# A perceiver block on one Trainium2 core: grouping the low-part subtractions and their waits, and moving a small subtraction to VectorE

## The chip, the cores and the metric

The kernel runs on one core of a Trainium2 chip. Its time is the device time of one execution in microseconds (us); lower is better. The core's engines each work through their own queue of instructions in order: TensorE (PE, its weight loads listed as PEld), VectorE (DVE), ScalarE (ACT), GpSimd (POOL) and SyncE (SP, which issues the DMAs). They wait for each other through counting semaphores: an instruction adds to a semaphore when it is done, and `wait_ge(s, n)` holds an engine's queue until the semaphore stands at n or more.

## The reference

Three layers with residuals act on x of 256 rows by 512; the change touches only the first, a cross attention over a context of 25088 rows:

```python
def proj(x, W, b):
    y = jnp.einsum('btd,ed->bte', x, W) + b
    return y.reshape(B, -1, H, DK).transpose(0, 2, 1, 3)
q = proj(Q, Wq, bq)          # Q = layernorm(x), 256 x 512
k = proj(K, Wk, bk)          # K = V = ctx_1024, 25088 x 512
v = proj(V, Wv, bv)
scores = jnp.einsum('bhqd,bhkd->bhqk', q, k) / jnp.sqrt(jnp.float32(DK))
attn = jax.nn.softmax(scores, axis=-1)
out = jnp.einsum('bhqk,bhkd->bhqd', attn, v)
```

Behind it come a self attention with a position bias (16 heads) and a mixture of 8 experts with two chosen per row; both use other code.

## The kernel before

**Chunks and steps.** The context is cut into 49 chunks of 512 rows. A main loop `step(c)` runs over c = -1 to 49 on every engine, each engine with its own body of the step. In step c, PE projects chunk c+1 into keys (h = 0) and values (h = 1) and computes scores and the weighted sum of chunk c; ACT and DVE do the softmax of chunk c and the copies out of PSUM for chunk c+1; POOL and ACT prepare the input of chunk c+2. A step has two halves, h = 0 and 1, and four groups g of two heads each.

**Splitting.** Every f32 operand X of a matmul is split into two f16 parts, high = f16(X), made by ACT, and low = X - high. A product takes three matmuls: high-high, low-high, high-low.

**Seven units for eight products.** The projection of a chunk (a 2 by 2 product of blocks, 2 x 256 elements a partition each) is done with seven block products per h, the "units" M1, M5, M6, M2, M7, M3, M4 in PE's order, each 12 matmuls of 256 columns (L1098). Each reads one of seven blocks x of the context: blocks 0, 1, 2 are parts of the chunk `ctx_f` itself, blocks 3 to 6 are sums t1 to t4 in `t_f`, which POOL forms in `ctx_sums` (L350, L351, L353, L355). M1 reads block 0, M5 block 3, M6 block 4, M2 block 1, M7 block 5, M3 block 2, M4 block 6. ACT makes the high parts of the blocks (`ctx_highs`: L452, L455, L457) and POOL the low parts (`ctx_lows`: L367, one instruction of 512 elements a partition for each block, seven in a chunk, in the order 0, 3, 4 in half 0 and 1, 5, 2, 6 in half 1). Every low part adds 1 to `ctx_low`; for h = 0, unit number n of chunk k waits for `ctx_low` to reach 7k + n + 1. The units of h = 1 read the same blocks. Chunk 0's low parts are made by DVE (`first_low`).

**Around the units on PE.** In step c the order is M1, scores of group 0 (L1115), M5, M6, weighted sum of an earlier group (L1133), M2, M7, scores 1, M3, weighted sum, M4; then the same with h = 1 and scores 2 and 3. M6 waits for a copy by ACT (`seed`), M7 for `add_u4` on DVE (L827), M4 for `add_c22`. M1 and M5 of the next h wait until DVE has read two of the blocks out of the banks (`block_lows`: L811, L814, L817).

**Around the softmax.** For a group, DVE takes the maxima (L789) and the running maximum `nmax` (L796), ACT the exponentials (`exps`, L531) into `prob`, then its high part (`p_highs`, L542); DVE makes its low part (`p_lows`, L802); SP turns both by DMA. Once for each half, POOL forms `dmax`, the difference between new and old maximum (`step_max`, L419); ACT makes `alpha` of it (L521), POOL rescales the accumulators with it (`rescale`: L404, L406, L409), and DVE adds the half's sum (L845).

**ACT's order in a half** (from L548 on): copies for the units, `p_highs`, `alphas`, `copy_m5`, `exps` of group 2h, `p_highs`, the high part of block C11, `ctx_highs(c + 2, odd, h)`, the high parts of C22 and C12, `exps` of group 2h + 1. **DVE's:** low part of C21, maxima 2h, `p_lows`, `add_u4`, `add_o`, `p_lows`, `add_c22`, low part of C11, maxima 2h + 1, low parts of C22 and C12. **POOL's:** `ctx_parts(c + 2, odd, h)`, `rescale`, `step_max`.

Of the kernel before, what the change touches and what calls it, by code (L numbers as in the profile page):

```python
# [16 lines left out]
ALU = mybir.AluOpType  # L17
ACT = mybir.ActivationFunctionType
# [53 lines left out]
def layer(nc, x, ctxt, wq, wk, wv, bv, cols, w_in, wg, w1, w2, w3, out):  # L72
    with ExitStack() as ctx:
# [178 lines left out]
        def _(sp):  # L255
# [7 lines left out]
            sp.dma_start(w_f[2][:, :, :], wv).then_inc(wv_loaded, 16)  # L263
            sp.dma_start(w_f[0][:, :, :], wq).then_inc(wq_loaded, 16)
            load_chunk(1, 1)
            sp.wait_ge(ctx_low, UNITS)
            load_chunk(2, 0)

            sp.wait_ge(tisa_out, 1)
# [12 lines left out]
            def step(c, odd):  # L282
                for g in range(NG):
                    if exists(c, 0):
                        turn_p(c, g)
                    if g == 0 and exists(c, 3) and after(c, 0):

                        sp.wait_ge(ctx_low, UNITS * (c + 2))
                        sp.sem_inc(may_load, 1)
                        load_chunk(c + 3, 1 - odd)  # L290
                    if isinstance(c, int) and c == NCH - 2 and g == 0:

                        sp.wait_ge(ctx_low, UNITS * NCH)
# [32 lines left out]
        def _(pool):  # L326
# [15 lines left out]
            def ctx_sums(k, odd):  # L342

                b11, b12 = ctx_f[odd][:, 0:2, 0:QUARTER], ctx_f[odd][:, 0:2, QUARTER:CH]
                b21, b22 = ctx_f[odd][:, 2:4, 0:QUARTER], ctx_f[odd][:, 2:4, QUARTER:CH]
                t1, t2, t3, t4 = (t_f[:, i, :, :] for i in range(4))
                pool.wait_ge(ctx_loaded[odd], 8 * k + (16 - 8 * odd))
                if after(k, -1):
                    pool.wait_ge(ctx_low, UNITS * k)
                pool.tensor_tensor(out=t1, in0=b12, in1=b11, op=ALU.subtract).then_inc(t_sum, 1)  # L350
                pool.tensor_tensor(out=t3, in0=b22, in1=b12, op=ALU.subtract).then_inc(t_sum, 1)  # L351
                pool.wait_ge(t_sum, 4 * k + 1)
                pool.tensor_tensor(out=t2, in0=b22, in1=t1, op=ALU.subtract).then_inc(t_sum, 1)  # L353
                pool.wait_ge(t_sum, 4 * k + 3)
                pool.tensor_tensor(out=t4, in0=t2, in1=b21, op=ALU.subtract).then_inc(t_sum, 1)  # L355

            def ctx_lows(k, odd, blocks):

                high, low = ctx_s[odd]
                sources = (ctx_f[odd][:, 0:2, 0:QUARTER], ctx_f[odd][:, 2:4, 0:QUARTER], ctx_f[odd][:, 2:4, QUARTER:CH],  # L360
                           *(t_f[:, i, :, :] for i in range(4)))
                for n in blocks:
                    if n in (0, 2):
                        pool.wait_ge(ctx_high, 2 * k + 1 + n // 2)
                    if n in (3, 5):
                        pool.wait_ge(t_high, 2 * k + 1 + n // 5)
                    pool.tensor_tensor(out=low[:, n, :, :], in0=sources[n], in1=high[:, n, :, :],  # L367
                                       op=ALU.subtract).then_inc(ctx_low, 1)

            def ctx_parts(k, odd, half):  # L370

                if half == 0:
                    ctx_sums(k, odd)
                    if after(k, -2):
                        pool.wait_ge(unit_done, 2 * UNITS * (k - 1))
                    ctx_lows(k, odd, (0, 3, 4))
                else:
                    ctx_lows(k, odd, (1, 5, 2, 6))

            def weight_sums(m):  # L380

# [30 lines left out]
            def step_max(c, half, odd):

                cols = slice(NB * half, NB * half + NB)
                n = 2 * c + half
                pool.wait_ge(nmax_done, NG * c + 2 * half + 2)
                if after(c, -1):
                    pool.wait_ge(alpha_done, n - 1)
                pool.tensor_tensor(out=dmax[:, cols], in0=nmax[odd][:, cols], in1=nmax[1 - odd][:, cols],  # L419
                                   op=ALU.subtract).then_inc(dmax_done, 1)  # L420

            def step(c, odd):
                for h in range(2):
                    if exists(c, 2):
                        ctx_parts(c + 2, odd, h)
                    if exists(c, -1) and h == 0:
                        rescale(c - 1, 1, 1 - odd)
                    if exists(c, 0) and h == 1:
                        rescale(c, 0, odd)
                    if exists(c, 0):  # L430
                        step_max(c, h, odd)

            ctx_sums(0, 0)
            weight_sums(1)
# [4 lines left out]
        def _(act):  # L439
# [8 lines left out]
            def ctx_highs(k, odd, half):  # L448

                if half == 0:  # L450
                    act.wait_ge(ctx_loaded[odd], 8 * k + (16 - 8 * odd))
                    act.activation(ctx_s[odd][0][:, 0:2, :, :].rearrange("p b t k -> p (b t) k"), ctx_f[odd][:, :, 0:QUARTER],  # L452
                                   ACT.Copy).then_inc(ctx_high, 1)
                else:
                    act.activation(ctx_s[odd][0][:, 2, :, :], ctx_f[odd][:, 2:4, QUARTER:CH], ACT.Copy).then_inc(ctx_high, 1)  # L455
                act.wait_ge(t_sum, 4 * k + 3 + half)
                act.activation(ctx_s[odd][0][:, 3 + 2 * half:5 + 2 * half, :, :], t_f[:, 2 * half:2 * half + 2, :, :],  # L457
                               ACT.Copy).then_inc(t_high, 1)

            def weight_highs(m):  # L460

# [193 lines left out]
        def _(dve):  # L655
# [70 lines left out]
            def first_low(n):  # L726
# [9 lines left out]
                else:  # L736
                    dve.wait_ge(t_high, n)
                    ins = dve.tensor_tensor(low[:, 1 + 2 * n:3 + 2 * n, :, :], t_f[:, 2 * n - 2:2 * n, :, :],
                                            high[:, 1 + 2 * n:3 + 2 * n, :, :], ALU.subtract)
                ins.then_inc(ctx_low, (1, 3, 1, 2)[n])  # L740

            weight_sums(0)
            for n in range(4):
# [89 lines left out]
            def add_c22(k, h):  # L833
# [24 lines left out]
            def step(c, odd):  # L858
                for h in range(2):
# [171 lines left out]
        def _(pe):  # L1031
# [37 lines left out]
            def unit(k, odd, h, m):  # L1069
# [3 lines left out]
                g, first = 2 * k + h, isinstance(k, int) and k == 0  # L1073
                fresh = role in (0, 3) and m in (M1, M5)
                if first and m in (M1, M5, M7, M3):
                    pe.wait_ge(w_split, 4 * h + (M1, M5, M7, M3).index(m) + 1)
                if h == 0:
                    pe.wait_ge(ctx_low, UNITS * k + n + 1)
                if m == M1:
                    if not isinstance(k, int) or g >= 1:  # L1080
                        pe.wait_ge(block_low, 4 * g - 3)
                elif m == M5:
# [216 lines left out]
```

## Time and profile before

| | us |
|---|---|
| time, median of 3 runs | 1673.18 |
| lowest and highest of the 3 | 1671.15, 1673.29 |
| the profiled execution, whole | 1671.15 |
| its span, first to last instruction | 1669.4 |
| PE busy (share of the span) | 1562.9 (94%) |
| DVE busy | 1328.2 (80%) |
| ACT busy | 1269.8 (76%) |
| POOL busy | 823.5 (49%) |

Busy times overlap. Matmuls are pipelined, so PE's busy share does not say how near to its peak it is. The steady part of the main loop runs from about 100 to 1270 us of the span. After it come the last steps of the loop and the two other layers.

### The profile page before, as it was taken

The numbers are of one execution on the slowest core, as the hardware profiler recorded it, in microseconds if no ns is written. First come the engines' busy times: TensorE is split into PE (matmuls) and PEld (weight loads), VectorE is DVE, ScalarE is ACT, GpSimd is POOL, SyncE is SP. The second block draws the span as 40 slices with busy tenths as digits, with TensorE's granted clock in tenths as the row PEclk, the third lists the DMA queues.
The fourth block names the chain that finished last, engine by engine and source line by source line (L and its number), as shares of the span: only waits on it lengthen the run. The fifth ranks groups of instructions, "written<-read, shape, count | busy, mean of one in ns | idle before, by whom it ended". The sixth has DMA issues, their size and how long they took to land.

```text
span 1669.4 us, 47958 instructions
## 1 busy us (share of the span) xinstructions
PE 1562.9 (94%) x17740; PEld 1277.0 (76%) x17740; DVE 1328.2 (80%) x1770; ACT 1269.8 (76%) x3075; POOL 823.5 (49%) x938
## 2 busy tenths in 40 slices
PE   3999999999999999999999999999999497999998
PEld 2788888888888888888888888888887365777776
DVE  7588888888888888888888888888887646767765
ACT  3588888888888888888888888888887444655554
POOL 5465765766667657667666676576663100000000
PEclk9999999999999999999999999999999575999999
DMA  4156445445454454454544544544556550555551
GB/s 170 40 110 143 121 113 133 113 126 132 108 137 126 107 139 116 115 138 107 131 128 111 139 122 110 136 112 123 134 114 159 140 189 1 190 197 212 196 196 43
DMA packets 442402, 216.02 MB, mean 129 GB/s; under 512 B 416736, under 2 KB 422880, under 8 KB 435568
## 3 DMA queue, kind: packets, MB, share of 16 engines
q1 hardware_dynamic: 442064, 215.07, 47.8%
q8 instruction: 34, 0.56, 0.1%
q10 hardware_dynamic: 288, 0.27, 0.1%
q14 instruction: 16, 0.13, 0.0%
HBM read 111.96 MB, written 0.56 MB: 67 GB/s over the span
## 4 chain that ended last, share of the span: by engine, by line
DVE 33%; PE 26%; ACT 20%; issue 18%; DMA 2%; DVEq 1%; POOL 0%; ACTq 0%; SPq 0%
ACT prob L531 14%; DVE cmax L789 11%; PE ps_proj L1233 9%; DVE p_s L802 6%; PE ps_proj L1098 6%; DVE nmax L796 5%; PE ps_o L1256 4%; ACT p_s L542 3%; DVE ps_proj L827 2%; DVE k_s L814 2%; DVE v_s L811 2%; PE ps_s L1115 2%; ACT v_s L507 1%; PE ps_s L1189 1%; PE ps_proj L1169 1%
## 5 line engine op out<-in xcount | busy, mean ns | idle before, releaser
L1098 PE MATMUL ps_proj<-ctx_s,wk_s 128*128 128x256 f16 x4116 | 501.1, 274 | 54.0 <-DVE ps_proj L827 27.6
L1098 PE MATMUL ps_proj<-wv_s,ctx_s 128*128 128x256 f16 x4116 | 489.8, 273 | 0.0
L1098 PEld LDWEIGHTS ps_proj<-ctx_s,wk_s 128*128 128x128 f16 x4116 | 386.5, 98 | 131.4 <-issue 84.8
L1098 PEld LDWEIGHTS ps_proj<-wv_s,ctx_s 128*128 128x128 f16 x4116 | 388.2, 98 | 62.8 <-issue 20.0
L531 ACT ACTIVATE prob<-ps_s,nmax 128x256 f32<-128x256 f32 x784 | 360.3, 473 | 79.1 <-DVE nmax L796 78.8
L367 POOL TENSOR_TENSOR ctx_s<-t_f,ctx_s 128x512 f16<-128x512 f32 x192 | 220.0, 1156 | 356.6 <-ACT ctx_s L457 356.6
L802 DVE SCALAR_TENSOR_TENSOR p_s<-prob,p_s 128x1024 f16<-128x1024 f32 x196 | 291.8, 1489 | 53.3 <-ACT p_s L542 53.3
L789 DVE TENSOR_REDUCE cmax<-ps_s 128x4 f32<-128x1024 f32 x196 | 238.1, 1215 | 7.1 <-PE ps_s L1115 7.1
L542 ACT ACTIVATE p_s<-prob 128x1024 f16<-128x1024 f32 x196 | 209.1, 1067 | 6.6
L367 POOL TENSOR_TENSOR ctx_s<-ctx_f,ctx_s 128x512 f16<-128x512 f32 x144 | 166.8, 1158 | 84.3 <-ACT ctx_s L452 84.3
L1233 PE MATMUL ps_proj<-x_s,wsp 128*128 128x256 f16 x1536 | 179.9, 274 | 4.2 <-issue 3.2
L1133 PE MATMUL ps_o<-v_s,pt_s 128*128 128x64 f16 x4704 | 172.2, 194 | 11.7 <-DMA pt_s<-p_s 11.7
L811 DVE TENSOR_TENSOR v_s<-ps_proj,v_s 128x512 f16<-128x512 f32 x196 | 129.7, 681 | 63.7 <-ACT v_s L507 63.6
L1133 PEld LDWEIGHTS ps_o<-v_s,pt_s 128*128 128x128 f16 x4704 | 166.0, 99 | 18.3 <-DMA pt_s<-p_s 13.5
L1233 PEld LDWEIGHTS ps_proj<-x_s,wsp 128*128 128x128 f16 x1536 | 151.0, 98 | 36.3 <-issue 3.5
L1115 PE MATMUL ps_s<-k_s,q_s 64*128 64x256 f16 x2352 | 163.7, 272 | 12.2 <-ACT prob L531 7.1
L531 ACT ACTIVATION_READ_ACCUMULATOR prob<-ps_s,nmax 128x1 f32 x784 | 160.9, 205 | 0.0
L1115 PEld LDWEIGHTS ps_s<-k_s,q_s 64*128 64x128 f16 x2352 | 99.1, 94 | 65.9 <-ACT prob L531 34.4
L507 ACT ACTIVATE v_s<-ps_proj 128x512 f16<-128x512 f32 x196 | 116.5, 595 | 40.7 <-PE ps_proj L1098 39.3
L817 DVE TENSOR_TENSOR k_s<-ps_proj,k_s 128x512 f16<-128x512 f32 x147 | 96.4, 681 | 62.2 <-ACT k_s L512 62.2
L907 DVE SCALAR_TENSOR_TENSOR wsp<-wst,wsp 128x1024 f16<-128x1024 f32 x96 | 114.6, 1222 | 31.0 <-ACT wsp L597 31.0
L796 DVE SCALAR_TENSOR_TENSOR nmax<-cmax,nmax 128x4 f32<-128x4 f32 x196 | 114.1, 582 | 10.4
(155 smaller groups left out, 1831.8 us busy)
## 6 DMA issues: line engine op xcount, KB each, us to landing
ctx_f<-ctxt_dram SPq DMA_DIRECT2D x49, 1024.0 KB, 5.2
wst<-w_dram SPq DMA_DIRECT2D x96, 512.0 KB, 4.7
pt_s<-p_s SPq DMA_TRANSPOSE x392, 2.7
w_in_sb<-w_in_dram SPq DMA_DIRECT2D x1, 3072.0 KB, 11.2
tisa<-tisa_scores SPq DMA_DIRECT2D x3, 1024.0 KB, 13.8
w_f<-wk_dram SPq DMA_DIRECT2D x1, 1024.0 KB, 7.7
w_f<-wv_dram SPq DMA_DIRECT2D x1, 1024.0 KB, 11.6
w_f<-wq_dram SPq DMA_DIRECT2D x1, 1024.0 KB, 13.3
```

Of the source, the lines that this page charges most:

```text
L367: pool.tensor_tensor(out=low[:, n, :, :], in0=sources[n], in1=high[:, n, :, :], op=ALU.subtract).then_inc(ctx_low, 1)
L507: ins = act.activation(out_v(0, odd, i, j), ps, ACT.Copy)
L531: ins = act.activation(prob[:, g % 2, (2 * b + r) * HC:(2 * b + r + 1) * HC], ps_s[:, b, r * HC:(r + 1) * HC], ACT.Exp, bias=nmax[odd][:, ...
L542: act.activation(p_s[:, g % 2, 0, :], prob[:, g % 2, :], ACT.Copy, scale=P_SCALE).then_inc(p_high, 1)
L789: dve.tensor_reduce(cmax[:, g % 2, :], ps_s[:, :, :].rearrange("p b (r k) -> p (b r) k", r=2), AX, ALU.max).then_inc(cmax_done, 1)
L796: dve.scalar_tensor_tensor(out=nmax[odd][:, 4 * g:4 * g + 4], in0=cmax[:, g % 2, :], scalar=-LOGIT_SCALE, in1=nmax[1 - odd][:, 4 * g:4 * g ...
L802: dve.scalar_tensor_tensor(out=p_s[:, g % 2, 1, :], in0=prob[:, g % 2, :], scalar=P_SCALE, in1=p_s[:, g % 2, 0, :], op0=ALU.mult, op1=ALU. ...
L811: ins = dve.tensor_tensor(out_v(1, odd, i, j), ps, out_v(0, odd, i, j), ALU.subtract)
L1098: ins = pe.matmul(ps_proj[:, bank(h, role), sub * QUARTER:(sub + 1) * QUARTER], lhsT, rhs, start=(fresh and sub == 0 and t == 0 and i == 0 ...
L1115: ins = pe.matmul(ps_s[:, head, r * HC:(r + 1) * HC], q_s[a][rows, g, r * P:(r + 1) * P], k_s[odd][b][rows, g, r * HC:(r + 1) * HC], start ...
L1133: ins = pe.matmul(ps_o[:, vg // 2, col:col + DK], pt_s[:, vg, a, 4 * head + tile, :], v_s[vodd][b][:, tile, u * DK:(u + 1) * DK], start=(i ...
L1233: ins = pe.matmul(ps_proj[:, u % 2, m * T:(m + 1) * T], wsp[a][:, (u // 2) % 2, m, col:col + P], x_s[b][:, t, :], start=(t == 0 and k == 0 ...
```

## The change

POOL makes the low parts in four instructions instead of seven: blocks 0 and 1 as one of 1024 elements in half 0, and in half 1 block 2 (512), blocks 3 and 4 (1024), blocks 5 and 6 (1024). ACT's two copies of t_f, of 1024 elements each, one of which stood in each half, now both stand in half 1 behind the copy of block 2. PE no longer waits for each block's low part; for every chunk but the first, M1 of h = 0 waits once, for all four low instructions of its chunk (`ctx_low` at 4(k + 1)). `step_max` moves from POOL, where it stood last in a half, to DVE, behind maxima 2h + 1 and ahead of the low parts of C22 and C12. SP's waits on `ctx_low` are counted in fours.

```diff
         def _(pool):
...
                 pool.wait_ge(ctx_loaded[odd], 8 * k + (16 - 8 * odd))
                 if after(k, -1):
-                    pool.wait_ge(ctx_low, UNITS * k)
+                    pool.wait_ge(ctx_low, DT * k)
...
-            def ctx_lows(k, odd, blocks):
+            def ctx_parts(k, odd, half):
 
                 high, low = ctx_s[odd]
-                sources = (ctx_f[odd][:, 0:2, 0:QUARTER], ctx_f[odd][:, 2:4, 0:QUARTER], ctx_f[odd][:, 2:4, QUARTER:CH],
-                           *(t_f[:, i, :, :] for i in range(4)))
-                for n in blocks:
-                    if n in (0, 2):
-                        pool.wait_ge(ctx_high, 2 * k + 1 + n // 2)
-                    if n in (3, 5):
-                        pool.wait_ge(t_high, 2 * k + 1 + n // 5)
-                    pool.tensor_tensor(out=low[:, n, :, :], in0=sources[n], in1=high[:, n, :, :],
-                                       op=ALU.subtract).then_inc(ctx_low, 1)
-
-            def ctx_parts(k, odd, half):
-
                 if half == 0:
                     ctx_sums(k, odd)
+
                     if after(k, -2):
                         pool.wait_ge(unit_done, 2 * UNITS * (k - 1))
-                    ctx_lows(k, odd, (0, 3, 4))
+                    pool.wait_ge(t_sum, 4 * k + 4)
+                    pool.wait_ge(ctx_high, 2 * k + 1)
+                    pool.tensor_tensor(out=low[:, 0:2, :, :].rearrange("p b t k -> p (b t) k"),
+                                       in0=ctx_f[odd][:, :, 0:QUARTER],
+                                       in1=high[:, 0:2, :, :].rearrange("p b t k -> p (b t) k"),
+                                       op=ALU.subtract).then_inc(ctx_low, 1)
                 else:
-                    ctx_lows(k, odd, (1, 5, 2, 6))
+                    pool.wait_ge(ctx_high, 2 * k + 2)
+                    pool.tensor_tensor(out=low[:, 2, :, :], in0=ctx_f[odd][:, 2:4, QUARTER:CH], in1=high[:, 2, :, :],
+                                       op=ALU.subtract).then_inc(ctx_low, 1)
+                    for n in range(2):
+                        pool.wait_ge(t_high, 2 * k + n + 1)
+                        pool.tensor_tensor(out=low[:, 3 + 2 * n:5 + 2 * n, :, :], in0=t_f[:, 2 * n:2 * n + 2, :, :],
+                                           in1=high[:, 3 + 2 * n:5 + 2 * n, :, :], op=ALU.subtract).then_inc(ctx_low, 1)
...
-                    if exists(c, 0):
-                        step_max(c, h, odd)
...
         def _(act):
...
                 else:
                     act.activation(ctx_s[odd][0][:, 2, :, :], ctx_f[odd][:, 2:4, QUARTER:CH], ACT.Copy).then_inc(ctx_high, 1)
-                act.wait_ge(t_sum, 4 * k + 3 + half)
-                act.activation(ctx_s[odd][0][:, 3 + 2 * half:5 + 2 * half, :, :], t_f[:, 2 * half:2 * half + 2, :, :],
-                               ACT.Copy).then_inc(t_high, 1)
+                    for n in range(2):
+                        act.wait_ge(t_sum, 4 * k + 3 + n)
+                        act.activation(ctx_s[odd][0][:, 3 + 2 * n:5 + 2 * n, :, :], t_f[:, 2 * n:2 * n + 2, :, :],
+                                       ACT.Copy).then_inc(t_high, 1)
...
         def _(dve):
...
+            def step_max(c, half, odd):
+
+                cols = slice(NB * half, NB * half + NB)
+                n = 2 * c + half
+                dve.wait_ge(nmax_done, NG * c + 2 * half + 2)
+                if after(c, -1):
+                    dve.wait_ge(alpha_done, n - 1)
+                dve.tensor_tensor(dmax[:, cols], nmax[odd][:, cols], nmax[1 - odd][:, cols], ALU.subtract).then_inc(dmax_done, 1)
...
                     if exists(c, 0):
                         maxima(c, 2 * h + 1, odd)
+                        step_max(c, h, odd)
...
         def _(pe):
...
                 if first and m in (M1, M5, M7, M3):
-                    pe.wait_ge(w_split, 4 * h + (M1, M5, M7, M3).index(m) + 1)
-                if h == 0:
-                    pe.wait_ge(ctx_low, UNITS * k + n + 1)
+                    part = (M1, M5, M7, M3).index(m) + 1
+                    pe.wait_ge(w_split, 4 * h + part)
+                    if h == 0:
+                        pe.wait_ge(ctx_low, part)
                 if m == M1:
+                    if h == 0 and not first:
+                        pe.wait_ge(ctx_low, DT * (k + 1))
```

DT is 4 and UNITS is 7.

## Rows read from the trace of the kernel before

**Rows 1.** Busy us (instructions) of PE, PEld, DVE, ACT, POOL; TensorE clock; DMA share; GB/s.

```profile
100.00:400.00 300.00, 292.09 (x3675) 245.02 (x3674) 254.63 (x329) 257.88 (x657) 194.24 (x224) 1.00 0.52 125
```

**Rows 2.** Timeline, chunks 2 and 48: POOL's last low part, PE's next M1.

```profile
90.84 1.16 POOL L367 TENSOR_TENSOR ctx_s<-t_f,ctx_s 128x512 f16<-128x512 f32 x1
...
91.60 1.30 PEld L1098 LDWEIGHTS ps_proj<-ctx_s,wk_s 128*128 128x128 f16 x12
...
1266.30 1.16 POOL L367 TENSOR_TENSOR ctx_s<-t_f,ctx_s 128x512 f16<-128x512 f32 x1
...
1267.06 1.30 PEld L1098 LDWEIGHTS ps_proj<-ctx_s,wk_s 128*128 128x128 f16 x12
```

**Rows 3.** Timeline from 800 us, PE's weight loads: M1, scores, M7.

```profile
807.06 1.30 PEld L1098 LDWEIGHTS ps_proj<-ctx_s,wk_s 128*128 128x128 f16 x12
...
808.57 0.55 PEld L1115 LDWEIGHTS ps_s<-k_s,q_s 64*128 64x128 f16 x12 [0.21 <-ACT prob L531]
...
814.70 1.22 PEld L1098 LDWEIGHTS ps_proj<-ctx_s,wk_s 128*128 128x128 f16 x12 [0.85 <-issue]
```

**Rows 4.** Who waited for whom, PE, 100 to 1300 us: total, times, longest.

```profile
PE ps_proj L1098 <- DVE ps_proj L827: 27.1, 45, 0.6
```

**Rows 5.** The page, part 5: POOL's low parts of the t_f blocks.

```profile
L367 POOL TENSOR_TENSOR ctx_s<-t_f,ctx_s 128x512 f16<-128x512 f32 x192 | 220.0, 1156 | 356.6 <-ACT ctx_s L457 356.6
```

**Rows 6.** Timeline from 800 us, ACT, in half 1 of the step.

```profile
802.52 0.62 ACT L455 ACTIVATE ctx_s<-ctx_f 128x512 f16<-128x512 f32 x1
803.04 1.05 ACT L457 ACTIVATE ctx_s<-t_f 128x1024 f16<-128x1024 f32 x1
...
805.35 0.60 ACT L507 ACTIVATE v_s<-ps_proj 128x512 f16<-128x512 f32 x1 [0.72 <-PE ps_proj L1098]
...
806.48 0.47 ACT L531 ACTIVATE prob<-ps_s,nmax 128x256 f32<-128x256 f32 x1 [0.53 <-DVE nmax L796]
```

**Rows 7.** Timeline from 800 us, POOL, across the boundary of two steps.

```profile
804.16 1.16 POOL L367 TENSOR_TENSOR ctx_s<-t_f,ctx_s 128x512 f16<-128x512 f32 x1 [7.34 <-ACT ctx_s L457]
...
806.39 1.16 POOL L367 TENSOR_TENSOR ctx_s<-t_f,ctx_s 128x512 f16<-128x512 f32 x1
...
807.50 0.21 POOL L404 TENSOR_TENSOR l_acc<-l_acc,alpha 128x8 f32<-128x8 f32 x1
...
808.82 0.21 POOL L419 TENSOR_TENSOR dmax<-nmax 128x8 f32<-128x8 f32 x1
...
808.98 1.28 POOL L350 TENSOR_TENSOR t_f<-ctx_f 128x512 f32<-128x512 f32 x1
...
811.44 1.27 POOL L353 TENSOR_TENSOR t_f<-ctx_f,t_f 128x512 f32<-128x512 f32 x1
...
812.79 2.14 POOL L355 TENSOR_TENSOR t_f<-t_f,ctx_f 128x512 f32<-128x512 f32 x1
```

**Rows 8.** Timeline from 800 us, DVE, over the same boundary and the next half.

```profile
802.17 1.23 DVE L802 SCALAR_TENSOR_TENSOR p_s<-prob,p_s 128x1024 f16<-128x1024 f32 x1 [0.93 <-ACT p_s L542]
...
805.76 0.69 DVE L796 SCALAR_TENSOR_TENSOR nmax<-cmax,nmax 128x4 f32<-128x4 f32 x1
...
806.37 1.27 DVE L811 TENSOR_TENSOR v_s<-ps_proj,v_s 128x512 f16<-128x512 f32 x2
...
810.88 0.63 DVE L796 SCALAR_TENSOR_TENSOR nmax<-cmax,nmax 128x4 f32<-128x4 f32 x1
811.43 2.37 DVE L802 SCALAR_TENSOR_TENSOR p_s<-prob,p_s 128x1024 f16<-128x1024 f32 x1
...
813.72 0.87 DVE L827 SCALAR_TENSOR_TENSOR ps_proj<-ps_proj,bk_d,m_f 128x256 f32<-128x256 f32 x2
...
824.13 0.16 DVE L796 SCALAR_TENSOR_TENSOR nmax<-cmax,nmax 128x4 f32<-128x4 f32 x1
```

**Rows 9.** Timeline of the start, ACT and DVE.

```profile
17.17 1.06 ACT L457 ACTIVATE ctx_s<-t_f 128x1024 f16<-128x1024 f32 x1 [4.70 <-POOL t_f L353]
...
19.21 1.58 DVE L722 SCALAR_TENSOR_TENSOR wk_s<-sum_f,wk_s 128x1024 f16<-128x1024 f32 x1 [3.19 <-ACT wk_s L473]
```

More of the change, by code:

```diff
@@ L265, in _ @@
             load_chunk(1, 1)
-            sp.wait_ge(ctx_low, UNITS)
+            sp.wait_ge(ctx_low, DT)
             load_chunk(2, 0)
@@ L286, in step @@
                     if g == 0 and exists(c, 3) and after(c, 0):
-                        sp.wait_ge(ctx_low, UNITS * (c + 2))
+                        sp.wait_ge(ctx_low, DT * (c + 2))
                         sp.sem_inc(may_load, 1)
@@ L291, in step @@
                     if isinstance(c, int) and c == NCH - 2 and g == 0:
-                        sp.wait_ge(ctx_low, UNITS * NCH)
+                        sp.wait_ge(ctx_low, DT * NCH)
                         sp.dma_start(w_in_sb[:, :, :], w_in).then_inc(w_in_loaded, 16)
@@ L410, in rescale @@
                                    op=ALU.add).then_inc(scaled, 1)
[L412 to L420, printed above, removed]
             def step(c, odd):
@@ L739, in first_low @@
                                             high[:, 1 + 2 * n:3 + 2 * n, :, :], ALU.subtract)
-                ins.then_inc(ctx_low, (1, 3, 1, 2)[n])
+                ins.then_inc(ctx_low, 1)
             weight_sums(0)
```

## The prediction

> **What bounds the kernel now.** I read first the busy time by stage: in the 300 us from 100 to 400 PE is busy 292 us, POOL 194, and the clock stands at 1.00 of its upper level [rows 1]. So the loop is paced by PE's queue, and POOL has room. Then the timeline of PE and POOL where two steps meet. The load of M1 starts at 91.60 for chunk 2 and at 1267.06 for chunk 48 [rows 2]: 46 steps in 1175.46 us, 25.55 us each, so one boundary (at 807 us) stands for all. PE's own gaps in a step are 0.21 us seams around the scores and one longer one, 0.85 us ahead of M7 of h = 0 [rows 3], put down in the list of waits to DVE's L827, 45 times 0.6 us [rows 4].
>
> The reader should now see how close POOL is. M1 of chunk 2 starts at 91.60, and the last of POOL's seven low parts of that same chunk runs from 90.84 to 92.00; for chunk 48 it is 1267.06 against 1266.30 to 1267.46, at the boundary in between 807.06 against 806.39 to 807.55 [rows 2, 3, 7]. The seven come in the order in which the units read them, so M1 needs only the first. POOL is idle 356.6 us in all ahead of half 1's low parts, behind ACT's copy of t_f [rows 5]: POOL isn't short of time, it is late because ACT's copy is late.
>
> **The change: the wait of M1.** It now needs the whole chunk. I rebuild when that is ready, with M1's old start at 807.06 as the zero. ACT's place does not move up: its copy of block 2 starts at 802.52 and ends at 803.14, behind which the first t_f copy ends at 804.09 and a second, at the same pitch of about 1.0, near 805.1 [rows 6]. POOL's three instructions can start at 803.14 plus 0.07 (the lag from 804.09 to 804.16 [rows 7]). But DVE's `p_lows` runs until 803.40, and a DVE instruction on two SBUF tensors and a POOL instruction don't overlap here: `nmax` takes 0.16 us with POOL idle and 0.63 or 0.69 with POOL busy, ending just as a POOL instruction ends; `p_lows` takes 2.37 us instead of 1.23 when POOL's L353 got in first, and POOL's L355 then takes 2.14 against 1.28 [rows 7, 8]. So POOL starts at about 803.35.
>
> The length of a 1024-element subtraction is not in the trace. From 512 elements (1156 ns [rows 5]) and 8 elements (0.21 us [rows 7]) comes 1.88 ns an element, so 2.12 us, or 2.08 from start to start; two of the old ones take 2.23 (806.39 to 807.50 is 1.11 each). I take 2.08 and keep 2.23 as the upper bound. Block 2 then ends at 804.46, blocks 3 and 4 at 806.54, blocks 5 and 6 at 808.65 as they show; 0.11 us later PE loads (as from `add_u4`'s end at 814.59 to 814.70 [rows 3, 8]). M1 starts at 808.8 instead of 807.06: 1.75 us a step. Bounds: 2.05 with the longer instructions; from below 0.6, which is what waiting for the last low part would cost even at its old end (807.55 + 0.11 - 807.06).
>
> The Trainium skill ("GPSIMD Engine Reference", section 3.1) gives 4497 ns for a two-input `tensor_tensor` of 2048 f32 elements. An estimate from it is 2.25 us for 1024, by which the step would lose about 2.05 us instead of 1.75.
>
> The stall comes back each step, since it is a cycle: M1 delayed delays M2 of h = 1, behind which ACT's C11 and `ctx_highs` stand, and they give POOL the next chunk. It falls on chunks 2 to 48, 47 times; chunk 1 is ready long before PE is done with the start.
>
> **What the stall gives back.** It gives DVE and ACT time, and POOL's sums come earlier seen from M1. Before, low parts' end (807.50) to t1 is 1.48 us with `step_max` in between (0.16); without it 1.32. L353 starts 4.38 after M1 (811.44 - 807.06); after, 0.15 before M1 + 1.32 + 2.46 for two sums = 3.65. That matters because of the chain behind the 0.85 us gap: `nmax` (810.88) waits for POOL's second sum, `p_lows` (811.43) then for L353, and `add_u4` follows at 813.72, behind which M7 starts [rows 3, 7, 8]. Maxima depend on the scores, 1.51 us after M1 as before, so `nmax` is asked for at about 3.65 to 3.8, and `p_lows` is through at about 6.3 instead of 6.74. M7 gains 0.45 us of the 0.64 that exceed a seam. Bounds: 0.64 and, if L353 slips in ahead of `nmax` and L355 ahead of `p_lows`, a loss of 0.8. Net: 1.75 - 0.45 = 1.3 a step, times 47 = 61 us.
>
> **ACT's order.** Half 1 has 1.05 us more ahead of C22, C12 and `exps` of group 3. There ACT was idle 0.72 and 0.53 [rows 6], 1.25 in all, which covers it; without that cover it would be 1.05 a step, but PE then waits for POOL anyway. Half 0 gets 1.05 less, in front of a wait for `nmax`: nothing gained.
>
> **`step_max` on DVE.** Alone it is 0.16 us like `nmax`. In half 1 it comes behind `nmax` just as POOL starts blocks 5 and 6, so it can wait 2.1 us and hold the C22 and C12 lows behind it (806.37 to 807.64 before [rows 8]) until 808.8 to 810.0. M5 needs C22, 2.27 us after M1 (1.51 to the scores, 0.55 of their loads, a seam of 0.21 [rows 3]), at 811.1; `seed` needs C12 at 810.1. Both just hold; with PE at its old pace they wouldn't, and it would cost up to 1 us. So 0, upper bound 0.3. `alpha` and `rescale` get `dmax` no later than they need it.
>
> **PE's removed waits, POOL's fewer instructions, SP.** Six waits on `ctx_low` go from PE; units that had none (h = 1) have the same seams, so 0. POOL saves three times 0.2 us and `step_max`, into its idle time. SP's load waits for a chunk's low parts that are over a step old: 0.
>
> **Start.** Chunk 0's first t_f copy waits 4.70 us for POOL at 17.17, and the weights' copies behind it keep DVE idle 3.19 us at 19.21 [rows 9]. Now the weights' copies go first. Chunk 0's low parts on DVE, and all that waits for them, come 2.4 us sooner (bounds 0 and 3.19).
>
> **Sum.** 1671.15 (the profiled execution, 2.0 under the median) + 61 - 2.4 = 1729.8; set against the median, 1731.8.
>
> **Rivals.**
> - *Stall without the gain* (POOL at 2.23 us an instruction, or the gap ahead of M7 stays): 1.75 to 2.05 a step, 1753 to 1767. For it: L353 and `nmax` meet within 0.1 us. Chance 0.2.
> - *Phases fall badly*: POOL gets ahead of both `nmax` and `p_lows`, M7 is 0.8 later: 1.75 + 0.8 = 2.55 a step, 1791. Against it: L355 must wait for L353's own semaphore, which let DVE in before [rows 7, 8]. The Trainium skill ("GPSIMD Engine Reference", section 8) says that POOL shares SBUF interfaces with VectorE instructions on two SBUF inputs, and the trace agrees by `nmax`'s 0.16 and 0.69. Chance 0.07.
> - *POOL nearly keeps up*: the copies or subtractions run shorter, the stall is 0.6 to 1.2. Net 0.15 to 0.75 a step, 1678 to 1706. Chance 0.1.
> - *Faster*: POOL is done by M1's old start, and the 0.64 ahead of M7 goes: 46 x 0.64 = 29, 2.4 at the start: 1642. It decides from the point where ACT's block 2 copy ends 1.75 us earlier. Against it: ACT is fed by PE and runs back to back there. Chance 0.04.
> - *The stall doesn't happen or is hidden*, all else equal: 1671 to 1675. POOL's last low part ends after M1's start already today, so this is nearly excluded. Chance 0.03.
>
> **How the numbers follow.** The forecast, 1712 to 1750 (1.0 to 1.65 net a step), has 0.56. The range of 8 in 10 reaches from there over the stall without the gain: 1710 to 1768. Faster by over 0.2% 0.04, within 0.2% 0.03, slower 0.93; 0.2% (3.3 us) is about what this kernel's measurement tells from no change.
>
> **What would show it.** Right: a step of 26.6 to 27.2 us; PE waiting 1.5 to 2 us ahead of M1, h = 0, put down to POOL's L367 form of 1024 elements, 47 times; that form at 2.1 us; the gap ahead of M7 near 0.4; the first low parts on DVE 2.4 us sooner. Wrong: a step near 25.5, or the wait ahead of M1 under 1 us, or the gap ahead of M7 grown. What would make me wrong is above all the order in which POOL and DVE get at SBUF, which I read off single cases.

## The result and the profile after

| | before | after |
|---|---|---|
| median, us (runs) | 1672.55 (4) | 1713.85 (4) |
| lowest and highest | 1671.15, 1673.29 | 1710.52, 1716.00 |
| profiled execution, whole | 1671.15 | 1712.28 |
| its span | 1669.4 | 1710.6 |

The ratio is 1.0246 with an interval of 1.0225 to 1.0268: 41 us slower, where 59 were forecast.

The busy time of 100 to 400 us, columns as in [rows 1], in the changed kernel:

```profile
100.00:400.00 300.00, 282.74 (x3540) 235.36 (x3538) 268.83 (x342) 249.69 (x634) 179.72 (x159) 1.00 0.51 122
```

PE fell from 292 us to 283 at the same clock, and DVE rose from 255 to 269 with its work hardly grown. PE's weight loads of M1 for chunks 2 and 48, as in [rows 2]:

```profile
92.87 1.21 PEld L1099 LDWEIGHTS ps_proj<-ctx_s,wk_s 128*128 128x128 f16 x12 [1.52 <-POOL ctx_s L376]
...
1309.01 1.21 PEld L1099 LDWEIGHTS ps_proj<-ctx_s,wk_s 128*128 128x128 f16 x12 [1.51 <-POOL ctx_s L376]
```

46 steps in 1216.14 us are 26.44 each, against 25.55: 0.88 a step, 40.7 us in all, and so nearly the whole loss. The loads between, around the boundary nearest to 807 us and the next one, answer to [rows 3]:

```profile
807.41 1.21 PEld L1099 LDWEIGHTS ps_proj<-ctx_s,wk_s 128*128 128x128 f16 x12 [1.69 <-issue]
...
812.89 2.57 PEld L1099 LDWEIGHTS ps_proj<-ctx_s,wk_s 128*128 128x128 f16 x24
...
814.26 1.21 PEld L1099 LDWEIGHTS ps_proj<-ctx_s,wk_s 128*128 128x128 f16 x12
...
833.87 1.21 PEld L1099 LDWEIGHTS ps_proj<-ctx_s,wk_s 128*128 128x128 f16 x12 [1.67 <-issue]
...
839.35 1.22 PEld L1099 LDWEIGHTS ps_proj<-ctx_s,wk_s 128*128 128x128 f16 x12
840.73 1.21 PEld L1099 LDWEIGHTS ps_proj<-ctx_s,wk_s 128*128 128x128 f16 x12 [0.16 <-DVE ps_proj L815]
```

Ahead of M1 stands a new gap. Ahead of M7 the old one of 0.85 has shrunk to 0.15 or 0.16: it is printed at 840.73, and lies inside the x24, where M2 is through at 814.11; the line at 814.26 is M7 alone, from a view that starts behind M2. M1's own loads, which start from a standstill now, take 1.21 us instead of 1.30. Added up over the 46 steps: +76.1 us ahead of M1 (1.66 each, 1.51 to 1.70, where 0.01 stood before), 39.2 down to 7.1 ahead of M7, -4.3 in M1's loads and -0.6 in M7's, 27.4 up to 29.2 ahead of the scores of h = 1. That makes +40.9 against 40.7.

The list of waits, 100 to 1330 us (total, times, longest), names the releasers, as [rows 4] did:

```profile
POOL ctx_s L372 <- ACT ctx_s L442: 358.0, 46, 8.4
...
PE ps_proj L1099 <- POOL ctx_s L376: 63.9, 46, 1.4
...
PEld ps_proj L1099 <- DVE ps_proj L815: 4.1, 26, 0.2
```

POOL is still idle for 358 us ahead of half 1's low parts [rows 5]. The page's groups of the three operations whose price was in question (busy, mean ns of one):

```profile
L372 POOL TENSOR_TENSOR ctx_s<-ctx_f,ctx_s 128x512 f16<-128x512 f32 x48 | 57.3, 1193 | 380.1 <-ACT ctx_s L442 380.1
...
L376 POOL TENSOR_TENSOR ctx_s<-t_f,ctx_s 128x1024 f16<-128x1024 f32 x96 | 202.0, 2123 | 0.0
...
L834 DVE TENSOR_TENSOR dmax<-nmax 128x8 f32<-128x8 f32 x98 | 143.3, 1462 | 3.4
```

POOL's timeline over the boundary, as in [rows 7]:

```profile
801.88 1.20 POOL L372 TENSOR_TENSOR ctx_s<-ctx_f,ctx_s 128x512 f16<-128x512 f32 x1 [7.74 <-ACT ctx_s L442]
803.04 4.21 POOL L376 TENSOR_TENSOR ctx_s<-t_f,ctx_s 128x1024 f16<-128x1024 f32 x2
...
808.53 1.26 POOL L349 TENSOR_TENSOR t_f<-ctx_f 128x512 f32<-128x512 f32 x1
...
810.99 1.27 POOL L352 TENSOR_TENSOR t_f<-ctx_f,t_f 128x512 f32<-128x512 f32 x1
812.33 2.21 POOL L354 TENSOR_TENSOR t_f<-t_f,ctx_f 128x512 f32<-128x512 f32 x1
```

And DVE's, as in [rows 8]:

```profile
805.22 2.05 DVE L834 TENSOR_TENSOR dmax<-nmax 128x8 f32<-128x8 f32 x1
...
811.05 1.23 DVE L784 SCALAR_TENSOR_TENSOR nmax<-cmax,nmax 128x4 f32<-128x4 f32 x1
812.20 1.21 DVE L790 SCALAR_TENSOR_TENSOR p_s<-prob,p_s 128x1024 f16<-128x1024 f32 x1
813.33 0.87 DVE L815 SCALAR_TENSOR_TENSOR ps_proj<-ps_proj,bk_d,m_f 128x256 f32<-128x256 f32 x2
```

`nmax` now waits out L352 whole (1.23 instead of 0.63), and `p_lows` then gets in ahead of L354 and takes 1.21 instead of 2.37. So `p_lows` is through 6.00 us after M1 (813.41 - 807.41), against 6.74 before.

ACT makes its two copies of t_f back to back, and in half 0 `dmax` waits too:

```profile
801.71 1.99 ACT L445 ACTIVATE ctx_s<-t_f 128x1024 f16<-128x1024 f32 x2
...
819.43 1.06 DVE L834 TENSOR_TENSOR dmax<-nmax 128x8 f32<-128x8 f32 x1
```

### The profile page after: what moved, and what is told of

Its sections match the earlier page's. It is cut to its first block, busy times and chain, and to the rows that moved or that the text cites. A ratio compares the mean times of both kernels' runs of the same rounds, so it can differ in the third digit from the quotient of the medians.

```text
span 1710.6 us, 47409 instructions
## 1 busy us (share of the span) xinstructions
PE 1566.7 (92%) x17740; PEld 1273.3 (74%) x17740; DVE 1420.7 (83%) x1868; ACT 1272.2 (74%) x3075; POOL 792.5 (46%) x696
## 4 chain that ended last, share of the span: by engine, by line
PE 32%; ACT 21%; DVE 19%; issue 15%; POOL 11%; DMA 1%; ACTq 0%; DVEq 0%; SPq 0%; POOLq 0%
ACT prob L519 14%; PE ps_proj L1099 10%; PE ps_proj L1234 9%; POOL ctx_s L376 8%; DVE cmax L777 8%; PE ps_o L1257 4%; DVE nmax L784 4%; PE ps_s L1116 4%; ACT p_s L530 3%; POOL ctx_s L372 3%; DVE k_s L802 2%; DVE ps_proj L825 2%; ACT ctx_s L442 2%; PE ps_s L1190 1%; PE ps_proj L1170 1%
## 5 line engine op out<-in xcount | busy, mean ns | idle before, releaser
L1099 PEld LDWEIGHTS ps_proj<-ctx_s,wk_s 128*128 128x128 f16 x4116 | 382.3, 98 | 175.9 <-issue 99.9
L1099 PEld LDWEIGHTS ps_proj<-wv_s,ctx_s 128*128 128x128 f16 x4116 | 388.2, 98 | 62.8 <-issue 19.4
L790 DVE SCALAR_TENSOR_TENSOR p_s<-prob,p_s 128x1024 f16<-128x1024 f32 x196 | 243.7, 1243 | 80.7 <-ACT p_s L530 80.7
L372 POOL TENSOR_TENSOR ctx_s<-ctx_f,ctx_s 128x512 f16<-128x512 f32 x48 | 57.3, 1193 | 380.1 <-ACT ctx_s L442 380.1
L376 POOL TENSOR_TENSOR ctx_s<-t_f,ctx_s 128x1024 f16<-128x1024 f32 x96 | 202.0, 2123 | 0.0
L1134 PEld LDWEIGHTS ps_o<-v_s,pt_s 128*128 128x128 f16 x4704 | 166.1, 99 | 15.2 <-DMA pt_s<-p_s 10.7
L366 POOL TENSOR_TENSOR ctx_s<-ctx_f,ctx_s 128x1024 f16<-128x1024 f32 x48 | 102.1, 2127 | 134.0 <-ACT ctx_s L439 134.0
L834 DVE TENSOR_TENSOR dmax<-nmax 128x8 f32<-128x8 f32 x98 | 143.3, 1462 | 3.4
L799 DVE TENSOR_TENSOR v_s<-ps_proj,v_s 128x512 f16<-128x512 f32 x196 | 125.4, 678 | 3.0 <-ACT v_s L495 3.0
L784 DVE SCALAR_TENSOR_TENSOR nmax<-cmax,nmax 128x4 f32<-128x4 f32 x196 | 106.2, 542 | 10.4
## 6 DMA issues: line engine op xcount, KB each, us to landing
tisa<-tisa_scores SPq DMA_DIRECT2D x3, 1024.0 KB, 14.5
w_f<-wv_dram SPq DMA_DIRECT2D x1, 1024.0 KB, 11.5
```

Source lines behind the costliest of these rows:

```text
L376: pool.tensor_tensor(out=low[:, 3 + 2 * n:5 + 2 * n, :, :], in0=t_f[:, 2 * n:2 * n + 2, :, :], in1=high[:, 3 + 2 * n:5 + 2 * n, :, :], op= ...
L784: dve.scalar_tensor_tensor(out=nmax[odd][:, 4 * g:4 * g + 4], in0=cmax[:, g % 2, :], scalar=-LOGIT_SCALE, in1=nmax[1 - odd][:, 4 * g:4 * g ...
L790: dve.scalar_tensor_tensor(out=p_s[:, g % 2, 1, :], in0=prob[:, g % 2, :], scalar=P_SCALE, in1=p_s[:, g % 2, 0, :], op0=ALU.mult, op1=ALU. ...
L799: ins = dve.tensor_tensor(out_v(1, odd, i, j), ps, out_v(0, odd, i, j), ALU.subtract)
L834: dve.tensor_tensor(dmax[:, cols], nmax[odd][:, cols], nmax[1 - odd][:, cols], ALU.subtract).then_inc(dmax_done, 1)
L1099: ins = pe.matmul(ps_proj[:, bank(h, role), sub * QUARTER:(sub + 1) * QUARTER], lhsT, rhs, start=(fresh and sub == 0 and t == 0 and i == 0 ...
```

## The experiments

Each ratio is to the kernel before on the same chip, with its interval. "Step" is the mean from M1 of chunk 2 to M1 of chunk 48.

**e1_wait_only: the wait alone.** The kernel before, in which M1 of h = 0 waits for the whole chunk.

```diff
-                if h == 0:
-                    pe.wait_ge(ctx_low, UNITS * k + n + 1)
+                if first and h == 0:
+                    pe.wait_ge(ctx_low, n + 1)
                 if m == M1:
+                    if h == 0 and not first:
+                        pe.wait_ge(ctx_low, UNITS * (k + 1))
```

> The kernel before with one thing changed: M1 of h = 0 waits for all seven low parts of its chunk, in the old order and sizes. Theory (the place of the work, not the grouped wait alone, makes the stall): the last low part ends 0.49 us after M1's old start, so M1 starts about 0.6 us late, and part of that comes back ahead of M7, where 0.85 us are open: net 0 to 0.6 us a step, 1671 to 1700. Rival (the grouped wait itself is the whole cost): the full 0.88 us a step that the changed kernel lost, about 1713.

Measured: 1669.83, ratio 0.9989 (0.9978 to 1.0000), step 25.54, a little below the expected range. The stall is there, 0.64 us ahead of M1, and costs nothing: ahead of M7 0.26 is left of the 0.85.

**e2_fine_waits: the change without the single wait.** Each unit waits again only for the instruction that makes its block.

```diff
+                if h == 0 and not first and m in (M1, M5, M7):
+                    pe.wait_ge(ctx_low, DT * k + {M1: 1, M5: 3, M7: 4}[m])
                 if m == M1:
-                    if h == 0 and not first:
-                        pe.wait_ge(ctx_low, DT * (k + 1))
```

> The changed kernel, but PE waits for each low instruction where its block is first used: M1 for the first, M5 for the third, M7 for the fourth. Theory (the one wait at M1 meets POOL's late end): the 1.68 us ahead of M1 go, since blocks 3 and 4 are ready before M5; but dmax on DVE now holds the low parts of C22 and C12 back against M5 and the seed, which costs up to 1 us a step: 1671 to 1700. Rival (POOL's or DVE's work, not the wait, sets the step): stays near 1713.

Measured: 1709.85, ratio 1.0222 (1.0205 to 1.0240), step 26.34. A miss, and the most telling run. The timeline of PE's loads, M1 and M7:

```profile
803.44 1.30 PEld L1099 LDWEIGHTS ps_proj<-ctx_s,wk_s 128*128 128x128 f16 x12
...
811.97 1.22 PEld L1099 LDWEIGHTS ps_proj<-ctx_s,wk_s 128*128 128x128 f16 x12 [1.66 <-issue]
```

The timeline of POOL's sums:

```profile
806.25 1.27 POOL L349 TENSOR_TENSOR t_f<-ctx_f 128x512 f32<-128x512 f32 x1
...
808.70 1.27 POOL L352 TENSOR_TENSOR t_f<-ctx_f,t_f 128x512 f32<-128x512 f32 x1
```

And of DVE's `p_lows`:

```profile
808.69 2.37 DVE L790 SCALAR_TENSOR_TENSOR p_s<-prob,p_s 128x1024 f16<-128x1024 f32 x1
```

M1 has no gap, and M7 has one of 1.66. POOL's lateness didn't go with the wait. Its first sum starts 2.81 us after M1 (before: 1.92), `p_lows` stands behind L352, and M7 behind `p_lows`. The same 1.7 us a step is lost at another unit.

**e3_pair_early: the order alone taken back.** The changed kernel, single wait and 1024-element forms kept; ACT's copy and POOL's low parts of blocks 3 and 4 stand in half 0 again.

```diff
-                    for n in range(2):
-                        pool.wait_ge(t_high, 2 * k + n + 1)
-                        pool.tensor_tensor(out=low[:, 3 + 2 * n:5 + 2 * n, :, :], ...
+                n = half
+                pool.wait_ge(t_high, 2 * k + n + 1)
+                pool.tensor_tensor(out=low[:, 3 + 2 * n:5 + 2 * n, :, :], ...
...
-                    for n in range(2):
-                        act.wait_ge(t_sum, 4 * k + 3 + n)
+                act.wait_ge(t_sum, 4 * k + 3 + half)
```

> The changed kernel with its single wait at M1 kept, but ACT's first t_f copy and POOL's low parts of blocks 3 and 4 back in half 0. Theory (the late place of the first pair makes the stall): POOL is done about 0.5 us before M1 wants to start, the stall goes, POOL's sums come some 0.9 us earlier than before and DVE reaches add_u4 in time, so M7's gap goes too: a step of 24.7 to 25.2 us, 1632 to 1655. Rival (a single wait for the chunk always costs): a step of 26 us or more, 1690 or more.

Measured: 1638.40, ratio 0.9795 (0.9779 to 0.9811), step 24.87. As expected, and faster than the kernel before. The timeline of POOL's last low parts and its next sum:

```profile
810.69 2.12 POOL L376 TENSOR_TENSOR ctx_s<-t_f,ctx_s 128x1024 f16<-128x1024 f32 x1
...
814.10 1.26 POOL L349 TENSOR_TENSOR t_f<-ctx_f 128x512 f32<-128x512 f32 x1
```

The timeline of PE's loads, M1 and M7:

```profile
813.09 1.30 PEld L1098 LDWEIGHTS ps_proj<-ctx_s,wk_s 128*128 128x128 f16 x12
...
818.91 2.53 PEld L1098 LDWEIGHTS ps_proj<-ctx_s,wk_s 128*128 128x128 f16 x24
```

The low parts end 0.28 us ahead of M1's load, so the single wait holds nothing, and M7 follows M2 without a gap.

**e4_max_on_pool.** The changed kernel with `step_max` back at the end of POOL's half.

```diff
         def _(pool):
...
+                    if exists(c, 0):
+                        step_max(c, h, odd)
...
         def _(dve):
...
                         maxima(c, 2 * h + 1, odd)
-                        step_max(c, h, odd)
```

> The changed kernel with step_max back on POOL, at its old place. Theory (on DVE it waits 1 to 2 us for POOL but holds nobody that PE needs): within 0.3 us a step of the changed kernel, 1700 to 1722. Rival (step_max on DVE is what costs): back by over 0.5 us a step, below 1690.

Measured: 1708.22, ratio 1.0218 (1.0201 to 1.0235), step 26.33, gap ahead of M1 1.67 on average, of M7 0.26. The scores of h = 1 lose their waits over a seam (19.4 us in all instead of 29.2); the gap ahead of M7 takes 4.7 us more (11.8 instead of 7.1).

**e7_seven_lows: the change ungrouped.** The changed kernel with each 1024-element subtraction as two of 512, in the same places; the edit for half 1 is shown, the one for half 0 is alike.

```diff
-                        pool.tensor_tensor(out=low[:, 3 + 2 * n:5 + 2 * n, :, :], ...
+                        for b in range(2 * n, 2 * n + 2):
+                            ins = pool.tensor_tensor(out=low[:, 3 + b, :, :], in0=t_f[:, b, :, :], ...
+                        ins.then_inc(ctx_low, 1)
```

> The changed kernel with each subtraction of 1024 elements done as two of 512, order, places and wait as they are. Theory (the stall ahead of M1 is the length of POOL's pass behind ACT's copies): two of 512 take 2.23 us against 2.08, so the stall grows by 0.3 us a step, some 10 to 15 us in all, 1721 to 1730. Rival (long instructions hurt DVE by holding the shared access to SBUF): faster than the changed kernel by over 5 us, below 1708.

Measured: 1728.34, ratio 1.0333 (1.0315 to 1.0350), step 26.80, gap ahead of M1 1.98 (1.95 on average). In these places grouping by itself is a gain of 0.37 us a step.

**e6_early_pool.** e3 and e4 together: grouped, old order of the pairs, `step_max` on POOL.

> The run with the first pair back in half 0 (1638.40 us), and step_max back on POOL too. Theory: step_max costs nothing that PE needs on either engine, within 0.25 us a step: 1627 to 1650. Rival (it is needed on DVE so that POOL's sums start 0.16 us earlier and let DVE's nmax in): slower by over 12 us, above 1650.

Measured: 1628.34, ratio 0.9739 (0.9723 to 0.9755), step 24.61. PE's loads show only the seams of 0.21 in the steady part. Against e3, which differs in `step_max` alone, that is 10 us or 0.26 a step, and all of it lies ahead of the scores of group 0 (21.4 us over 46 steps in e3, 9.7 here), as at the boundary near 813 us in e3:

```profile
814.85 0.55 PEld L1115 LDWEIGHTS ps_s<-k_s,q_s 64*128 64x128 f16 x12 [0.45 <-ACT prob L518]
```

So with POOL's order early, `step_max` on DVE does cost PE time, though the time is inside the expected range.

**e10_fine_u4_first and e9_u4_first: M7's work ahead of `p_lows`.** DVE forms `add_u4` of h = 0 before `p_lows`, in e2's kernel (e10) and in the kernel before (e9).

```diff
+                    if exists(c, 1) and h == 0:
+                        add_u4(c + 1, h)
                     pc, pg = back(c, 2 * h, 1)
                     if exists(pc, 0):
                         p_lows(pc, pg)
-                    if exists(c, 1):
+                    if exists(c, 1) and h == 1:
                         add_u4(c + 1, h)
```

> The run with the waits per block (1709.85 us), and on DVE add_u4 of h = 0 ahead of the low part of the probabilities instead of behind it. There the stall went from M1 (0) to M7 (1.66 us), behind add_u4. Theory (POOL's late end shifts its sums, DVE's p_lows waits for one of them, and add_u4 stands behind p_lows): add_u4 now runs right after M6, M7's gap goes, and some of it comes back later in the step, as p_lows is 0.9 us later: 25.0 to 25.8 us a step, 1645 to 1685. Rival (add_u4 itself or what it reads is late): M7 still waits over 1 us, 1700 or more.

> The kernel before with the same swap on DVE alone. Theory: its 0.85 us ahead of M7 are due to p_lows waiting for POOL's third sum, so they go; less is kept as p_lows and all behind it are later: 0.2 to 0.8 us a step, 1635 to 1663. Rival (the order of POOL and DVE has no part in the gap): no change, 1669 to 1676.

Measured: e10 1666.49, ratio 0.9969 (0.9957 to 0.9982), step 25.40; e9 1690.36, ratio 1.0109 (1.0092 to 1.0126), step 25.89. M7's gap is gone in both, which shows that M7 had been late because `add_u4` stood behind `p_lows`. In e9 that didn't make the kernel faster but slower, against the forecast. DVE's timeline in e9:

```profile
824.59 0.88 DVE L827 SCALAR_TENSOR_TENSOR ps_proj<-ps_proj,bk_d,m_f 128x256 f32<-128x256 f32 x2 [0.76 <-PE ps_proj L1100]
825.38 2.09 DVE L802 SCALAR_TENSOR_TENSOR p_s<-prob,p_s 128x1024 f16<-128x1024 f32 x1
```

POOL's:

```profile
825.12 1.27 POOL L355 TENSOR_TENSOR t_f<-t_f,ctx_f 128x512 f32<-128x512 f32 x1
```

And who waited for whom on PE, 100 to 1330 us:

```profile
PEld ps_s L1117 <- ACT prob L531: 58.7, 91, 3.5
...
PEld ps_o L1135 <- DMA pt_s<-p_s: 37.0, 49, 3.0
```

DVE now idles 0.76 us for PE and then meets L355, so `p_lows` ends 8.09 us after M1 (827.47 - 819.38) instead of 6.74, and the weighted sum and the scores wait in M7's place (in the kernel before these two waits come to 0.6 and 26.2 us up to 1250).

**e8_max_on_dve.** The kernel before with `step_max` moved to DVE as in the change.

> The kernel before with step_max moved to DVE alone. Theory: it waits for POOL's instruction in hand, up to 1.1 us, ahead of the low parts of C22 and C12, which nearly holds the seed and M5; POOL's sums come 0.16 us earlier: 1660 to 1680. Rival (the move was a gain that the other parts covered): below 1660.

Measured: 1665.33, ratio 0.9957 (0.9940 to 0.9973), step 25.39. This part of the change alone is a small gain: POOL's sums start 0.16 us sooner after M1, and the gap ahead of M7 is 0.69.

**e12_order_only: one swap in the kernel before.** POOL does block 2 ahead of block 5, which waits for ACT's later copy. Seven low parts, fine waits; PE's counts follow the new order, as do DVE's for chunk 0 (not shown).

```diff
-                    ctx_lows(k, odd, (1, 5, 2, 6))
+                    ctx_lows(k, odd, (1, 2, 5, 6))
...
-                    pe.wait_ge(ctx_low, UNITS * k + n + 1)
+                    pe.wait_ge(ctx_low, UNITS * k + (1, 2, 3, 4, 6, 7, 7)[n])
```

> The kernel before with POOL's half 1 in the order 1, 2, 5, 6 instead of 1, 5, 2, 6, all seven instructions and the waits per block kept (counts adapted). Block 2 no longer waits behind block 5 for ACT's t_f copy, so POOL ends about 1.1 us earlier in the step and its sums with it. Theory (POOL's end sets how DVE and POOL meet): DVE gets to add_u4 earlier, M7's gap goes as in the two runs with the first pair early: a step of 24.6 to 25.1 us, 1628 to 1652. Rival (the grouping into four instructions brings those runs' gain): no change, 1668 to 1676.

Measured: 1635.26, ratio 0.9790 (0.9773 to 0.9807), step 24.76. As expected. POOL's timeline:

```profile
805.94 1.20 POOL L367 TENSOR_TENSOR ctx_s<-ctx_f,ctx_s 128x512 f16<-128x512 f32 x1 [5.28 <-ACT ctx_s L455]
807.09 2.26 POOL L367 TENSOR_TENSOR ctx_s<-t_f,ctx_s 128x512 f16<-128x512 f32 x2
...
810.80 1.27 POOL L350 TENSOR_TENSOR t_f<-ctx_f 128x512 f32<-128x512 f32 x1
```

Its M1 starts at 809.77, so the first sum starts 1.03 us after M1 instead of 1.92, and M7 has no gap. The 1.2 us that block 2 takes now lie where POOL had waited for ACT.

**e11_late_wv_sums: the start.** The changed kernel; POOL holds the sums for the value weights until DVE has made chunk 0's low parts.

```diff
             ctx_sums(0, 0)
+            pool.wait_ge(ctx_low, DT)
             weight_sums(1)
```

> The changed kernel with POOL's sums of the value weights at the start held until DVE has made chunk 0's low parts. In the changed kernel DVE works from 11.6 to 28.2 us without idle time, its 1024-element instructions taking 2.28 us beside POOL against 1.22 alone. Theory (the 2.4 us forecast for the start were lost to POOL and DVE taking turns): those instructions fall to about 1.2 us, chunk 0's low parts are done 3 us or more sooner, and M1 of chunk 1 starts 1 to 4 us before 67.36: 1709 to 1713. Rival (another chain holds the start): M1 of chunk 1 stays at 67.4 or later, 1713 to 1718.

Measured: 1713.68, ratio 1.0252 (1.0235 to 1.0269); M1 of chunk 1 at 67.72 against 67.36. A miss, though its first half came as said. DVE's start in the changed kernel, from the timeline:

```profile
16.00 2.28 DVE L710 SCALAR_TENSOR_TENSOR wk_s<-sum_f,wk_s 128x1024 f16<-128x1024 f32 x1
...
26.49 1.75 DVE L723 TENSOR_TENSOR ctx_s<-ctx_f,ctx_s 128x512 f16<-128x512 f32 x1
```

And in this one:

```profile
20.48 1.21 DVE L711 SCALAR_TENSOR_TENSOR wk_s<-sum_f,wk_s 128x1024 f16<-128x1024 f32 x1
...
23.35 0.68 DVE L724 TENSOR_TENSOR ctx_s<-ctx_f,ctx_s 128x512 f16<-128x512 f32 x1
...
30.39 1.37 DVE L748 TENSOR_SCALAR tisa_e<-rel,cols_sb 128x512 f32<-128x512 f32 x1
```

The low parts are through at 24.03 instead of 28.24. But POOL's held sums now meet DVE's next work, where L748 takes 1.37 instead of 0.49, and PE's first 60 matmuls, begun 0.63 us sooner (37.92 against 38.55), took 9.53 us instead of 8.55. Their stretch by the columns of [rows 1]:

```profile
36.00:42.00 6.00, 4.08 (x20) 2.92 (x21) 5.59 (x9) 1.84 (x4) 0.00 (x0) 0.50 0.00 0
```

The clock stands at 0.50, the lower level of 1.2 GHz, after 14.5 us without a matmul; in the changed kernel it stood at 1.00 in this stretch, after 15.2. It was low once more behind M1 of chunk 1, where the changed kernel had 1.00:

```profile
68.00:72.00 4.00, 4.00 (x29) 2.56 (x28) 0.44 (x1) 0.81 (x2) 3.27 (x3) 0.62 0.00 0
```

There M1's loads took 2.27 us instead of 1.21, and M1 of chunk 2 started 1.90 us later than in the changed kernel (94.77 against 92.87). I can't say what makes the difference in the clock from one execution of each, and what holds M1 of chunk 1 stays open too: the low parts 4.2 us sooner didn't bring it forward.

**e13_early_pool_start.** e6 with the same hold.

> The fastest version so far (first pair early, step_max on POOL, 1628.34 us) with the same hold of POOL at the start. Theory: 1 to 4 us less, 1624 to 1627.5. Rival: no change or a loss, 1628 to 1632.

Measured: 1627.88, ratio 0.9738 (0.9722 to 0.9754), step 24.61, against 0.9739 for e6: nothing gained that can be measured.

**What the runs say together.** The start of POOL's first sum after M1's load, the two gaps on PE at one boundary near 800 us, and the step:

| kernel | first sum after M1 | gap ahead of M1 | ahead of M7 | step |
|---|---|---|---|---|
| e6 | 0.89 | 0 | 0 | 24.61 |
| e3 | 1.01 | 0 | 0 | 24.87 |
| e12 | 1.03 | 0 | 0 | 24.76 |
| after | 1.12, 1.14 | 1.69, 1.67 | 0.15, 0.16 | 26.44 |
| e7 | 1.13 | 1.98 | 0.15 | 26.80 |
| e4 | 1.28 | 1.70 | 0.24 | 26.33 |
| e1 | 1.30 | 0.64 | 0.26 | 25.54 |
| e8 | 1.76 | 0 | 0.69 | 25.39 |
| before | 1.92 | 0 | 0.85 | 25.55 |
| e2 | 2.81 | 0 | 1.66 | 26.34 |

M7's gap is the first column less 1.0 to 1.15, or nothing, in every row. From e2 to the change, which differ in the single wait alone, the stall of 1.69 moves the first column from 2.81 to 1.12. A stall ahead of M1 lowers that column by its own length as long as something of M7's gap is left. The change's loss is thus how late POOL ends its low parts relative to PE, whichever wait shows it. The column doesn't tell the whole of the three fastest rows: e3 loses 0.26 a step to e6 by `step_max` on DVE, and e12, not grouped, lies between them.

## Why the prediction was right or wrong

- **The whole: right in direction and path, with luck in the size.** 1731.8 was forecast and 1713.85 measured, 2 us inside the lower end of the forecast's own 1712 to 1750. The net of 0.88 us a step lies below its 1.0 to 1.65, above the 0.15 to 0.75 of "POOL nearly keeps up"; the step of 26.44 lies below the 26.6 to 27.2 that was to show it right. (By its own sum 1.0 to 1.65 a step gives 1716 to 1748, not 1712 to 1750.) Its misses have both signs, and about 4 us of them cancel, as the terms below show.
- **M1's wait: right.** 1.75 us forecast, 1.66 measured, put down to POOL's L376, on each of 47 chunks. The rebuilding held link by link: second t_f copy behind the first on ACT (ending 3.71 us ahead of M1, forecast 3.7), subtraction at 2.12 us (2123 ns), M1 0.16 us after POOL's end. e3 shows the cause: with the pair of blocks 3 and 4 back in half 0, the same wait holds nothing. By the Trainium skill ("GPSIMD Engine Reference", section 3.1) the estimate was 2.25; the measurement decides for 2.12.
- **What the stall gives back: mis-sized, and the main miss.** 0.45 us a step was put in, 0.70 came (39.2 to 7.1 us over 46 steps). L353's place after M1 was forecast at 3.65 and is 3.58. The failing step is the one after it: `p_lows` was said to be through at 6.3 us after M1, and is at 6.00. It ends 4.8 to 4.9 us behind the start of POOL's first sum whichever way DVE and POOL take their turns (before 6.74 - 1.92, after 6.00 - 1.12, e2 7.62 - 2.81), as it has L353 and its own 1.2 us to go through. So it moves one for one with POOL: from the forecast's own 3.65 for L353 and the 2.36 from L353's start to the end of `p_lows` before (811.44 to 813.80) comes 6.0, not 6.3. M7 starts 6.85 us after M1 instead of 7.64, which holds the 0.70 and M1's shorter loads. Of the 0.85, 0.15 is left, where the forecast left a seam of 0.21. 0.25 a step, 46 times, is 11.5 of the 17 us by which the forecast was too high. M1's wait put 0.1 a step too high and M1's loads below make 4 to 5 us each; the scores of h = 1 (1.8) and the start (2.3) go the other way.
- **M1's loads: left out.** 0.09 us a chunk faster from a standstill, 4.3 us.
- **`step_max` on DVE: right in mechanism, not quite 0.** It waits 2.05 us in half 1 and 1.06 in half 0 for a difference of 8 elements. Moved by itself (e8) it is even a gain of 0.4%. In the change it costs 0.21 us a step at the scores of h = 1 (9.8 us in all) and gives back 0.10 ahead of M7; e4's step is 0.10 shorter. With the early order it costs 0.26 (e3 against e6). All are inside the bound of 0.3, at other places than M5 and `seed`, which the forecast had looked at.
- **ACT's order at no cost: not contradicted.** M5 and M6 run on without a gap behind the scores, and no gap on PE is put down to ACT's copies for them. No run moves ACT's copy without POOL's pair, so its own price isn't shown.
- **Start: wrong.** 2.4 us forecast, 0.37 for the low parts (28.24 against 28.61) and 0.11 at M1 of chunk 1. The idle time did go, but DVE's instructions then ran into POOL's sums one by one: from 16.00 to 28.24 all six take 1.75 to 2.29 us. I had counted the cover of DVE's idle time and not who was behind it.
- **Rivals.** "Phases fall badly" did not occur: `nmax` fell behind L352, but `p_lows` got in before L354. The Trainium skill ("SBUF — State Buffer", section "SBUF: two separate sides") has the shared pair of ports as a lock held for a whole instruction, and the trace agrees, with `nmax` of 4 elements ending with POOL's instruction after 0.63, 0.76 or 1.23 us. "Faster" was called possible if ACT's block 2 copy came earlier; it needed less, an order in which block 2, which doesn't need ACT's late copy of t_f, doesn't stand behind it (e12), or the first pair back in half 0 (e3).

## What to carry to other kernels

Where a stall and a later gap lie on one loop, add a gap only after asking what the stall moves: here 0.70 us of 1.66 came back at once, and in e1 all of a stall of 0.64. Removing the wait that shows the loss (e2) only moves it; look for the engine whose end is late relative to the bound one, and put ahead of its late input whatever doesn't need that input (e12 and e6, 2.1% and 2.6% faster than the kernel before). And an operation moved from one engine to another is to be priced against what the other one runs at that moment, not by its own length (0.16 us alone, 1.46 on average here).

## What was not expected of the hardware

- On DVE, a `tensor_scalar` with one tensor from SBUF (L748 in e11) also took 1.37 us beside POOL's sums, instead of 0.49 without. The Trainium skill ("SBUF — State Buffer", section "Who interferes with whom") names `tensor_scalar` among those that can take both ports.
- POOL's subtraction into f16 of 1024 elements took 2.12 us, two of 512 took 2.26; its sum in f32 of 512 took 1.27.
- The first 60 matmuls after 13 to 15 us of rest took 8.20 (before), 8.55 (after) and 9.53 us (e11); the granted clock was 0.50 in the last.
